# Reordering the cross attention's turned scores, GpSimd's weight remainders and the router's bias in a fused two-layer kernel

## The chip, the cores and the metric

The kernel runs on the 8 cores of one Trainium2 chip. Each core has its own engines: TensorE (PE in the rows; PEld is its weight load), VectorE (DVE), ScalarE (ACT), GpSimd (POOL) and SyncE (SP, which here issues the DMAs). The cores do not talk to each other: each has two of the 16 batch entries and reads all of the weights. The metric is the device time of the slowest core in microseconds (us), as a median over several executions.

## What is computed

Two layers, each an attention-like block and a mixture of experts, on x of 16 x 128 tokens x 256 features. Every block adds its result, times tanh of a gate, to x:

```python
x = x + tanh(g_xattn[0]) * L0_xattn(layernorm(x), ctx)      # depool: decayed pick of context rows + projection
x = x + tanh(g_ffn[0])   * L0_ffn(layernorm(x))             # 8 experts, top 2, silu-gated, hidden 1024
x = x + tanh(g_xattn[1]) * L1_xattn(layernorm(x), ctx)      # cross attention, 16 heads of 64
x = x + tanh(g_ffn[1])   * L1_ffn(layernorm(x))             # latent attention, router, 8 experts, gelu, hidden 512
```

The two parts that the change touches are the cross attention and the routers (the router's bias is `router_b` in the second layer, `bg` in the first):

```python
sim = einsum('bhid,bhjd->bhij', q * DH**-0.5, k)            # k has one null key in front
attn = softmax(sim); out = attn @ v                         # v has one null value in front
...
probs = softmax(mla_out @ router_w + router_b)              # second layer: top 2 of 8
gate_logits = x @ Wg + bg                                   # first layer: top 2 of 8
```

## The kernel before

Each core holds its 2 x 128 tokens in on-chip memory all the way. The weights stream in from HBM in 38 chunks of 1 MB (class `Stream`). For accuracy every fp32 weight is split into a bf16 high part, which ScalarE makes (L215), and a bf16 remainder, the "low part", which GpSimd makes for most chunks in four pieces of 128x512 (L222, `W.low`). Every product is then three bf16 passes. Activations are split in the same way on ScalarE and VectorE.

Each engine has one program, written out by hand, and runs it in that order; semaphores tie the engines together. No scheduler is in it. So a step that waits holds back all that stands behind it on its engine.

The stages of a core, by the trace's time: set-up and the first block until 33 us, the first layer's experts (L919 up, L938 down) until 174 us, the cross attention until 221 us, the latent attention until 245 us, the router and the second layer's experts until the end.

**Cross attention** (class `Cross`). For each of the two batch entries b, TensorE makes the scores with queries as rows (`scores`, L1142), and VectorE takes the largest of each head (`largest`, L1272), joins it with the null key's score (`maxima`, L1284), copies the negated maxima to fp32 (L1288) and forms the null key's difference (L1289). TensorE turns the maxima (`turn_maxima`, L1152), ScalarE copies them to bf16 (`copy_maxima`, L1220), and TensorE makes the scores once more with keys as rows (`turned_scores`, L1165), adding the negated maxima by a selection matrix (L1168). ScalarE takes the exponentials of each bank twice, as bf16 and as fp32 (`exps`, L1231 and L1232), VectorE makes their remainder (`exps_low`, L1297), and TensorE sums rows and multiplies with the values (`values`, L1180 and L1187). VectorE then adds the null value's share and divides (`normalise`, L1303 to L1311, and L1101 for the last half); GpSimd makes the null value's share (`null_values`, L1095) and the other divisions (`divide_on_pool`, L1101). A turn, a projection and two layer norms follow (L1198 to L1341).

**GpSimd in this stage** makes the low parts of chunks 31 to 34 (`REST` is 31: these are weights of experts 1 to 4 of the second layer, and that of chunk 33 also frees the buffer into which chunk 37 is loaded), with the attention's steps between them.

**Fillers.** `keep_clock(bank, n)` issues n matmuls of 128x512 on ones into a bank that nobody reads (L145), so that TensorE is not idle.

**Routers** (class `Gate`). For each batch entry `logits` puts the bias into the bank by a matmul of one row in fp32 (L741), then adds six small matmuls (L745). In the second layer VectorE copies the logits (L758), takes the largest (L759) and subtracts it (L760); ScalarE takes the exponential (L773), loads the table of the next function (L139) and starts on the experts' activations (L959, L963).

Of the kernel before, what the change touches and what calls it, by code (L numbers as in the profile page):

```python
# [17 lines left out]
ALU = mybir.AluOpType  # L18
AX = mybir.AxisListType
# [4 lines left out]
NT = BATCH // NCORES  # L24
T = NT * P
D = 256
KD = D // P
CTX = 512
KC = CTX // P
E = 8  # L30
# [663 lines left out]
class Gate:  # L694
# [35 lines left out]
    def split(self, dve):  # L730
# [2 lines left out]
        dve.wait_ge(self.s_split, 1)  # L733
        dve.tensor_tensor(self.w[:, 1, :, :], self.wraw[:, :, :], self.w[:, 0, :, :], ALU.subtract).then_inc(self.s_split, 1)

    def logits(self, pe):
        pe.wait_ge(self.s_split, 2)
        pe.wait_ge(self.s_w, 32)
        for b in range(NT):
            out = self.S.ps[:, self.bank, b * E:b * E + E]  # L740
            pe.matmul(out, self.S.ones_row[:, :], self.brow[:, :], start=True, stop=False)  # L741
            n = 0
            for wp, ap in PASSES:
                for k in range(KD):
                    mm = pe.matmul(out, self.S.zt[:, ap, k, b * P:b * P + P],  # L745
                                   self.w[:, wp, k, :], start=False, stop=(n == 3 * KD - 1))
                    n += 1
        mm.then_inc(self.s_lg, 1)

# [3 lines left out]
    def shifted(self, dve):  # L753

        logits = self.S.ps[:, self.bank, 0:NT * E].rearrange("p (t e) -> p t e", e=E)
        dve.wait_ge(self.s_lg, 1)
        if self.top_of_probs:
            self.S.link(dve.tensor_copy(self.lg[:, :, :], logits))  # L758
            self.S.link(dve.tensor_reduce(self.top[:, :], self.lg[:, :, :], AX.X, ALU.max))  # L759
            dve.tensor_tensor(self.pr[:, :, :], self.lg[:, :, :], self.row(self.top[:, :]), ALU.subtract).then_inc(self.s_sub, 1)  # L760
        else:
            dve.tensor_copy(self.lg[:, :, :], logits).then_inc(self.s_sub, 1)
            dve.wait_ge(self.s_sub, 1)
            self.S.link(dve.tensor_reduce(self.val[:, 0, :], self.lg[:, :, :], AX.X, ALU.max))
# [887 lines left out]
def build(nc, A, out):  # L1652
    with Scope(nc, "g") as g:
        stage = lambda name: Prefixed(g, name)
        S = Shared(nc, stage("sh"))
        W = Stream(stage("ws"), A)
        n0 = Norm(S, stage("n0"), 0)
        nx, n2 = Norm(S, stage("nx"), 3, n0.z), NormEach(S, stage("n2"), (0, 4), n0.z)
        gate0 = Gate(S, stage("g0"), W, A["L0_ffn_Wg"], A["L0_ffn_bg"], A["L0_ffn_b2"], 2, False, 1.0, 1)
        gate1 = Gate(S, stage("g1"), W, A["L1_ffn_router_w"], A["L1_ffn_router_b"], A["L1_ffn_b2"], 3, True, 0.3, 6)  # L1660
# [4 lines left out]
        cross = Cross(S, stage("xa"), A, W, kv, nx)  # L1665
# [13 lines left out]
        REST = AHEAD + 3 * E  # L1679
# [26 lines left out]
        @block.gpsimd  # L1706
        def _(pool):
            dp.consts(pool)
            gate0.consts(pool)
            gate1.consts(pool)  # L1710
            for i in range(AHEAD):
                if not W.on_vector(i):
                    W.low(pool, i)
            for e in range(E):
                for i in batch(e):
                    if not W.on_vector(i):
                        W.low(pool, i)
                if e == 0:
                    cross.consts(pool)
                if e == 1:  # L1720
                    la.consts(pool)
                if e >= 2:
                    for n in range(2 * (e - 2), min(2 * (e - 1), la.PIECES)):
                        la.split_piece(pool, n)
            pool.wait_ge(nx.s_lo, 1)
            for i in range(REST, REST + 3):
                W.low(pool, i)
            for b in range(NT):
                cross.null_values(pool, b)
            W.low(pool, REST + 3)  # L1730
            for b in range(NT):
                for half in range(2 if b < NT - 1 else 1):
                    cross.divide_on_pool(pool, b, half)
            pool.wait_ge(n2.s_lo, NT)
            for i in range(REST + 4, Stream.N):
                W.low(pool, i)
# [102 lines left out]
        @block.tensor  # L1839
        def _(pe):  # L1840
            pe.wait_ge(S.s_consts, Depool.CONSTS)
            dp.turn_columns(pe)
            dp.sum_lengths(pe)
            dp.count_hits(pe)
            dp.sum_steps(pe)
            kv.turn(pe)
            dp.turn_tokens(pe)
            dp.turn_weights(pe)
            dp.spread_rows(pe)
            S.keep_clock(pe, 7, 4)  # L1850
            kv.keys(pe, 0, low=False)
            dp.products(pe)
            kv.keys(pe, 1, low=False)
            n0.turn(pe)
            biases.turn(pe, COLB)
            kv.keys(pe, 0, low=True)
            kv.keys(pe, 1, low=True)
            pe.wait_ge(n0.s_lo, 1)
            gate0.logits(pe)
            for n in range(N0 + LAG):  # L1860
                if n == 1:
                    pe.wait_ge(gate0.s_sub, 1)
                    pe.wait_ge(biases.s_cols, 2)
                if n < N0:
                    ffn0.up(pe, n)
                if n == N0:
                    kv.values(pe, 0)
                if n == LAG:
                    pe.wait_ge(kv.s_klo, 1)
                if n == 4:  # L1870
                    pe.wait_ge(kv.s_klo, 4)
                if n >= LAG:
                    ffn0.down(pe, n - LAG)
                if n == 6:
                    gate0.turn_weights(pe)
                if n == 8:
                    gate0.biases(pe)

            kv.values(pe, 1)
            pe.wait_ge(ffn0.s_y, NT * (E - 1))  # L1880
            kv.values(pe, 2, 0)
            nx.turn(pe)
            kv.values(pe, 2, 1)
            kv.values(pe, 3)
            cross.queries(pe)
            pe.wait_ge(kv.s_vlo, 4)
            cross.null_scores(pe, 0)
            for half in range(2):
                cross.scores(pe, 0, half)
            cross.null_scores(pe, 1)  # L1890
            for half in range(2):
                cross.scores(pe, 1, half)
            cross.turn_maxima(pe, 0)
            S.keep_clock(pe, 0, 2)
            cross.turned_scores(pe, 0, 0)
            cross.turn_maxima(pe, 1)
            cross.turned_scores(pe, 0, 1)
            cross.turned_scores(pe, 1, 0)
            cross.values(pe, 0, 0)
            cross.turned_scores(pe, 1, 1)  # L1900
            cross.values(pe, 0, 1)
            cross.values(pe, 1, 0)
            S.keep_clock(pe, 3, 7)
            cross.values(pe, 1, 1)
            cross.turn_outputs(pe, 0)
            S.keep_clock(pe, 7, 3)
            cross.project(pe, 0)
            cross.turn_outputs(pe, 1)
            la.biases(pe, 0)
            cross.project(pe, 1)  # L1910
            la.biases(pe, 1)
            la.value_biases(pe)
            n2.turn(pe, 0)
            S.keep_clock(pe, 3, 4)
            la.project(pe, 0)
            n2.turn(pe, 1)
            S.keep_clock(pe, 3, 2)
            la.scores(pe, 0)
            la.project(pe, 1)
            S.keep_clock(pe, 4, 2)  # L1920
            la.turn_maxima(pe, 0)
            S.keep_clock(pe, 4, 2)
            la.turned_scores(pe, 0, 0)
            la.scores(pe, 1)
            la.turned_scores(pe, 0, 1)
            pe.wait_ge(la.s_mx, 1)
            S.keep_clock(pe, 4, 4)
            la.turn_maxima(pe, 1)
            S.keep_clock(pe, 4, 2)
            for half in range(2):  # L1930
                la.turned_scores(pe, 1, half)
            for half in range(2):
                la.values(pe, 0, half)
            la.out_biases(pe)
            la.values(pe, 1, 0)
            la.turn_outputs(pe, 0)
            la.values(pe, 1, 1)
            la.output(pe, 0)
            la.turn_outputs(pe, 1)
            la.output(pe, 1)  # L1940

            S.keep_clock(pe, 3, 5)
            pe.wait_ge(la.s_lo, 1)
            gate1.logits(pe)
            for n in range(N1 + LAG):
                if n < N1:
                    ffn1.up(pe, n)
                if n == 6:
                    gate1.turn_weights(pe)
                if n >= LAG:  # L1950
                    ffn1.down(pe, n - LAG)
                if n == 8:
                    gate1.biases(pe)
# [149 lines left out]
```

## Time and profile before

| What | us |
|---|---|
| median of the runs shown | 297.65 |
| lowest and highest of the runs shown | 296.72, 318.18 |
| the profiled execution's own time | 298.72 |
| its span on the slowest core (core 3) | 297.0 |
| the spans of the other seven cores | 292.8 to 295.9 |
| busy on core 3: PE, PEld, DVE, ACT, POOL | 268.2, 222.1, 193.0, 186.7, 165.6 |

The profiled execution has a span of 297.0 us from the first to the last instruction of core 3 and a time of 298.72 us; 1.72 us lie outside of the span. All times of instructions are those of core 3, from the start of its span. A busy PE includes the fillers and the overlap of pipelined matmuls.

### The profile page before, as it was taken

To read this page: it belongs to the slowest core of one execution; us is meant where nothing else is said; L and a number is where in the kernel's file an instruction comes from. 1 tells how busy PE (TensorE), PEld (TensorE's weight loads), DVE (VectorE), ACT (ScalarE), POOL (GpSimd) and SP (SyncE) were. 2 spreads that over 40 slices of the span, in tenths; PEclk is the share of its full clock that TensorE was granted. 3 is DMA by queue.
4 is the path that set the end of the run, shared out by engine and by line. 5 is a ranking of instruction groups with operands and counts; after the bars stand their busy time and mean duration, and the time that the engine had idled before them with its cause. 6 is when DMAs were issued, how large, how long until landed. Compare 5 with 4: busy or idle time off the path is not lost. (4 is left out here: it accounts for less than half of the span.)

```text
span 297.0 us, 6662 instructions; the slowest of 8 cores (292.8 to 297.0 us)
## 1 busy us (share of the span) xinstructions
PE 268.2 (90%) x2713; PEld 222.1 (75%) x2713; DVE 193.0 (65%) x373; ACT 186.7 (63%) x320; POOL 165.6 (56%) x177
## 2 busy tenths in 40 slices
PE   1896787999999899999999999869999889999993
PEld 1685576878888788888888766747787566888882
DVE  3758569899477967474644835888588743764443
ACT  2765736959767568585858666657526755974550
POOL 3083686496999996969697707878105000470000
PEclk9999879799999999999999999998999768999998
DMA  6999985877677186658584740750000000000001
GB/s 183 255 262 311 319 203 173 217 221 243 200 253 241 46 291 194 231 156 239 173 266 162 258 165 1 231 197 2 2 2 0 2 3 0 3 2 0 2 0 36
DMA packets 24971, 42.66 MB, mean 144 GB/s; under 512 B 1842, under 2 KB 17260, under 8 KB 24940
## 3 DMA queue, kind: packets, MB, share of 16 engines
q1 hardware_dynamic: 24780, 42.10, 46.6%
q8 instruction: 21, 0.34, 0.5%
q10 hardware_dynamic: 160, 0.14, 0.1%
q14 instruction: 10, 0.08, 0.1%
HBM read 41.97 MB, written 0.26 MB: 142 GB/s over the span
## 5 line engine op out<-in xcount | busy, mean ns | idle before, releaser
L222 POOL TENSOR_TENSOR g_ws_split<-g_ws_raw,g_ws_split 128x512 bf16<-128x512 f32 x104 | 128.4, 1269 | 84.1 <-ACT g_ws_split L215 63.2
L919 PE MATMUL banks<-g_sh_zt,g_ws_split 128*128 128x256 bf16 x960 | 115.0, 276 | 6.3 <-DVE g_e_hg L979 3.8
L919 PEld LDWEIGHTS banks<-g_sh_zt,g_ws_split 128*128 128x128 bf16 x960 | 94.3, 99 | 20.1 <-DVE g_e_hg L979 5.3
L215 ACT ACTIVATE g_ws_split<-g_ws_raw 128x1024 bf16<-128x1024 f32 x72 | 72.0, 1055 | 3.6 <-DMA g_ws_raw<-in_L_xattn_Wkv 3.6
L938 PE MATMUL banks<-g_ws_split,g_e_hg 128*128 128x256 bf16 x576 | 71.5, 276 | 0.7 <-DVE g_e_hg L979 0.7
L938 PEld LDWEIGHTS banks<-g_ws_split,g_e_hg 128*128 128x128 bf16 x576 | 56.8, 99 | 8.3 <-issue 1.0
L979 DVE TENSOR_TENSOR g_e_hg<-banks,g_e_hg 128x512 bf16<-128x512 f32 x48 | 33.0, 688 | 31.3 <-ACT g_e_hg L963 31.1
L973 DVE SCALAR_TENSOR_TENSOR banks<-banks,g_eb_col,g_e_acted 128x256 f32<-128x256 f32 x64 | 28.2, 486 | 26.8 <-PE banks L919 26.8
L963 ACT ACTIVATE g_e_hg<-banks 128x512 bf16<-128x512 f32 x48 | 28.6, 596 | 22.5 <-DVE banks L973 22.0
L957 ACT ACTIVATE g_e_acted<-banks,g_eb_col 128x256 f32<-128x256 f32 x64 | 26.9, 472 | 19.9 <-PE banks L919 19.8
L222 DVE TENSOR_TENSOR g_ws_split<-g_ws_raw,g_ws_split 128x2048 bf16<-128x2048 f32 x10 | 24.7, 2466 | 0.1
L959 ACT ACTIVATE banks<-banks,g_eb_col 128x256 f32<-128x256 f32 x32 | 13.0, 444 | 13.1 <-PE banks L919 13.1
L989 DVE SCALAR_TENSOR_TENSOR g_sh_x<-banks,g_g_cw,g_sh_x 128x256 f32<-128x256 f32 x32 | 13.9, 476 | 4.8 <-PE banks L938 4.8
L222 POOL TENSOR_TENSOR g_ws_split<-g_ws_split 128x512 bf16<-128x512 f32 x8 | 11.0, 1410 | 7.2 <-ACT g_ws_split L215 7.2
L550 PE MATMUL banks<-kx_ctxT,g_ws_split 128*128 128x256 bf16 x96 | 12.7, 297 | 0.5 <-ACT g_ws_split L215 0.5
L145 PE MATMUL banks<-g_sh_ones 128*128 128x512 bf16 x37 | 11.7, 439 | 0.8 <-DVE g_la_mx L1614 0.8
L550 PEld LDWEIGHTS banks<-kx_ctxT,g_ws_split 128*128 128x128 bf16 x96 | 10.0, 107 | 3.3 <-issue 0.8
L139 ACT ACT_TABLE_LOAD x7 | 9.0, 1283 | 3.4 <-issue 3.3
L567 PE MATMUL banks<-g_ws_split,kx_ctxT 128*128 128x512 bf16 x48 | 10.8, 379 | 0.0
L567 PEld LDWEIGHTS banks<-g_ws_split,kx_ctxT 128*128 128x128 bf16 x48 | 4.7, 97 | 5.0
L145 PEld LDWEIGHTS banks<-g_sh_ones 128*128 128x128 bf16 x37 | 3.9, 112 | 4.1 <-issue 1.6
L1626 DVE TENSOR_TENSOR g_xa_pt<-banks,g_xa_pt 128x512 bf16<-128x512 f32 x8 | 5.2, 685 | 1.7 <-ACT banks L1589 1.7
(274 smaller groups left out, 304.6 us busy)
## 6 DMA issues: line engine op xcount, KB each, us to landing
g_ws_raw<-in_L_ffn_W SPq DMA_DIRECT2D x22, 1024.0 KB, 6.4
g_ws_raw<-in_L_ffn_w SPq DMA_DIRECT2D x16, 512.0 KB, 4.2
g_ws_raw<-in_L_xattn_Wkv SPq DMA_DIRECT2D x4, 1024.0 KB, 8.4
g_ws_split<-in_L_ffn_W SPq DMA_DIRECT2D x2, 1024.0 KB, 20.8
g_ws_raw<-in_L_xattn_Wq SPq DMA_DIRECT2D x1, 1024.0 KB, 5.5
g_ws_raw<-in_L_xattn_Wout SPq DMA_DIRECT2D x1, 1024.0 KB, 5.9
dp_ctx<-in_ctx SPq DMA_DIRECT2D x1, 512.0 KB, 6.2
g_sh_x<-in_x SPq DMA_DIRECT2D x1, 256.0 KB, 2.7
```

Of the source, the lines that this page charges most:

```text
L145: pe.matmul(self.ps[:, bank, :], self.ones[:, 0:P], self.ones[:, :], start=True, stop=True)
L215: act.activation(self.split[:, i % self.SPLIT, 0, cols], self.source(i)[:, cols], ACT.Copy).then_inc(self.s_high, 1)
L222: last = eng.tensor_tensor(self.split[:, i % self.SPLIT, 1, cols], self.source(i)[:, cols], self.split[:, i % self.SPLIT, 0, cols], ALU.su ...
L550: mm = pe.matmul(self.S.ps[:, bank, (m % 2) * T:(m % 2 + 1) * T], self.stream.part(Stream.KEYS + i, wp, 2)[:, j, m * P:m * P + P], self.ct ...
L567: mm = pe.matmul(self.S.ps[:, self.VBANKS[q], :], self.ctxT[:, ap, k, b * P:b * P + P], self.stream.part(Stream.VALUES + k // 2, wp, 2)[:, ...
L919: mm = pe.matmul(self.S.ps[:, bank, i * T:(i + 1) * T], self.in_weights(which, wp)[:, k, m * P:m * P + P], self.S.zt[:, ap, k, :], start=( ...
L938: mm = pe.matmul(self.S.ps[:, self.YB[e % 2], b * D:(b + 1) * D], self.hg[:, n % self.SLOTS, ap, i * T + b * P:i * T + (b + 1) * P], self. ...
L957: act.activation(dst, src, ACT.Silu, bias=self.bcol[:, 0, col:col + 1]).then_inc(self.s_act, 1)
L963: act.activation(self.hg[:, n % self.SLOTS, 0, :], self.product_bank(n), ACT.Copy).then_inc(self.s_hi, 1)
L973: dve.scalar_tensor_tensor(out=self.product_bank(n)[:, cols], in0=self.product_bank(n)[:, cols], scalar=self.bcol[:, 1, col:col + 1], in1= ...
L979: dve.tensor_tensor(self.hg[:, n % self.SLOTS, 1, :], self.product_bank(n), self.hg[:, n % self.SLOTS, 0, :], ALU.subtract).then_inc(self. ...
L989: dve.scalar_tensor_tensor(out=S.x[:, b, :], in0=S.ps[:, self.YB[e % 2], b * D:(b + 1) * D], scalar=self.gate.cw[:, b, e:e + 1], in1=S.x[: ...
```

## The change

Three things are written in another order, and one small step is taken out.

In the cross attention TensorE now makes both halves of the turned scores of batch 0 before it turns the maxima of batch 1. A wait for the first `largest` of batch 1 (`s_mx` 3) and three and two fillers into bank 4 stand around that turn.

GpSimd now makes the low part of chunk 33 after `null_values`, and that of chunk 34 after the three divisions.

The routers' bias matmuls stand in a function of their own, `spread_bias`, which TensorE runs ahead of its wait for the normalised tokens. In the second layer they stand ahead of the fillers, of which there are now four and not five. VectorE no longer copies the logits of the second layer, but reads them from the bank.

```diff
+    def spread_bias(self, pe):
+        pe.wait_ge(self.s_w, 32)
+        for b in range(NT):
+            pe.matmul(self.S.ps[:, self.bank, b * E:b * E + E], self.S.ones_row[:, :], self.brow[:, :],
+                      start=(b == 0), stop=False, skip_group_check=True)
+
     def logits(self, pe):
         pe.wait_ge(self.s_split, 2)
-        pe.wait_ge(self.s_w, 32)
         for b in range(NT):
             out = self.S.ps[:, self.bank, b * E:b * E + E]
-            pe.matmul(out, self.S.ones_row[:, :], self.brow[:, :], start=True, stop=False)
...
         if self.top_of_probs:
-            self.S.link(dve.tensor_copy(self.lg[:, :, :], logits))
-            self.S.link(dve.tensor_reduce(self.top[:, :], self.lg[:, :, :], AX.X, ALU.max))
-            dve.tensor_tensor(self.pr[:, :, :], self.lg[:, :, :], self.row(self.top[:, :]), ALU.subtract).then_inc(self.s_sub, 1)
+            self.S.link(dve.tensor_reduce(self.top[:, :], logits, AX.X, ALU.max))
+            dve.tensor_tensor(self.pr[:, :, :], logits, self.row(self.top[:, :]), ALU.subtract).then_inc(self.s_sub, 1)
...
             pool.wait_ge(nx.s_lo, 1)
-            for i in range(REST, REST + 3):
+            for i in range(REST, REST + 2):
                 W.low(pool, i)
             for b in range(NT):
                 cross.null_values(pool, b)
-            W.low(pool, REST + 3)
+            W.low(pool, REST + 2)
             for b in range(NT):
                 for half in range(2 if b < NT - 1 else 1):
                     cross.divide_on_pool(pool, b, half)
+            W.low(pool, REST + 3)
             pool.wait_ge(n2.s_lo, NT)
...
+            gate0.spread_bias(pe)
             pe.wait_ge(n0.s_lo, 1)
             gate0.logits(pe)
...
             S.keep_clock(pe, 0, 2)
-            cross.turned_scores(pe, 0, 0)
+            for half in range(2):
+                cross.turned_scores(pe, 0, half)
+            pe.wait_ge(cross.s_mx, 3)
+            S.keep_clock(pe, 4, 3)
             cross.turn_maxima(pe, 1)
-            cross.turned_scores(pe, 0, 1)
+            S.keep_clock(pe, 4, 2)
             cross.turned_scores(pe, 1, 0)
...
-            S.keep_clock(pe, 3, 5)
+            gate1.spread_bias(pe)
+            S.keep_clock(pe, 3, 4)
             pe.wait_ge(la.s_lo, 1)
             gate1.logits(pe)
```

TensorE in the cross attention, before, at the turn of batch 1's maxima (L1152 turns `g_xa_nmx`; L1165 and L1168 are turned scores, here the last of batch 0's first half and the first of its second):

```order
L1165 MATMUL banks<-g_xa_qt,g_kv_kt 128x128 x6
L1168 MATMUL banks<-g_xa_nmxT,g_xa_sel 128x128 x2
L1152 MATMUL banks<-g_sh_ident,g_xa_nmx 128x128 [waits g_xa_nmx]
L1165 MATMUL banks<-g_xa_qt,g_kv_kt 128x128 [waits g_xa_sel,g_xa_nmxT]
L1165 MATMUL banks<-g_xa_qt,g_kv_kt 128x128 x5
```

The same place in the changed kernel, where the lines are three higher (the two rows at the top end batch 0's second half, and the turned scores at the bottom are batch 1's):

```order
L1168 MATMUL banks<-g_xa_qt,g_kv_kt 128x128 x6
L1171 MATMUL banks<-g_xa_nmxT,g_xa_sel 128x128 x2
L145 MATMUL banks<-g_sh_ones 128x512 [waits g_xa_mx]
L145 MATMUL banks<-g_sh_ones 128x512 x2
L1155 MATMUL banks<-g_sh_ident,g_xa_nmx 128x128 [waits g_xa_nmx]
L145 MATMUL banks<-g_sh_ones 128x512 x2
L1168 MATMUL banks<-g_xa_qt,g_kv_kt 128x128 [waits g_xa_sel,g_xa_nmxT]
```

The second half of batch 0's turned scores no longer stands behind the wait for batch 1's maxima.

GpSimd in the cross attention, before (L222 are the pieces of low parts, L1095 the null values, L1101 the divisions):

```order
L222 TENSOR_TENSOR g_ws_split<-g_ws_raw,g_ws_split 128x512 x20
L1095 TENSOR_TENSOR g_xa_o<-g_xa_pn,g_xa_nv 128x1024 x2
L222 TENSOR_TENSOR g_ws_split<-g_ws_raw,g_ws_split 128x512 x4
L1101 TENSOR_TENSOR g_xa_o<-g_xa_o,g_xa_rsum 128x512 x3
L222 TENSOR_TENSOR g_ws_split<-g_ws_raw,g_ws_split 128x512 x12
```

And in the changed kernel:

```order
L222 TENSOR_TENSOR g_ws_split<-g_ws_raw,g_ws_split 128x512 x16
L1098 TENSOR_TENSOR g_xa_o<-g_xa_pn,g_xa_nv 128x1024 x2
L222 TENSOR_TENSOR g_ws_split<-g_ws_raw,g_ws_split 128x512 x4
L1104 TENSOR_TENSOR g_xa_o<-g_xa_o,g_xa_rsum 128x512 x3
L222 TENSOR_TENSOR g_ws_split<-g_ws_raw,g_ws_split 128x512 x16
```

Four pieces (one chunk) moved from ahead of the null values to behind them, and four from ahead of the divisions to behind them.

TensorE at the second router, before (L1566 is the latent attention's output, L741 the bias, L745 the logits, L919 the first expert):

```order
L1566 MATMUL banks<-g_la_aoT,g_la_ow 128x128
L145 MATMUL banks<-g_sh_ones 128x512 x5
L741 MATMUL banks<-g_g_brow,g_sh_ones_row 128x8 [waits g_g1_w,g_g1_split,g_la_lo]
L745 MATMUL banks<-g_g_w,g_sh_zt 128x8 x6
L741 MATMUL banks<-g_g_brow,g_sh_ones_row 128x8
L745 MATMUL banks<-g_g_w,g_sh_zt 128x8 x6
L919 MATMUL banks<-g_sh_zt,g_ws_split 128x256 [waits g_ws_lowp]
```

And in the changed kernel:

```order
L1569 MATMUL banks<-g_la_aoT,g_la_ow 128x128
L739 MATMUL banks<-g_g_brow,g_sh_ones_row 128x8 [waits g_g1_w]
L739 MATMUL banks<-g_g_brow,g_sh_ones_row 128x8
L145 MATMUL banks<-g_sh_ones 128x512 x4
L749 MATMUL banks<-g_g_w,g_sh_zt 128x8 [waits g_g1_split,g_la_lo]
L749 MATMUL banks<-g_g_w,g_sh_zt 128x8 x11
L922 MATMUL banks<-g_sh_zt,g_ws_split 128x256 [waits g_ws_lowp]
```

Both bias matmuls moved ahead of the fillers and of the wait for the tokens (`g_la_lo`), and one filler is gone.

## Rows read from the trace of the kernel before

**Rows 1.** Stretches of core 3: busy us (instructions) by engine, granted clock, DMA share, GB/s.

```profile
190.00:195.00 5.00, 3.44 (x91) 2.66 (x91) 4.87 (x8) 2.52 (x5) 4.51 (x4) 1.00 0.71 212
200.00:205.00 5.00, 5.00 (x135) 4.61 (x132) 3.96 (x8) 4.45 (x10) 5.00 (x5) 0.75 0.02 3
```

**Rows 2.** Chain that ended last, cross attention: start us, us on the chain, what.

```profile
191.73 1.04 DVE g_xa_nmxb L1284 x2
192.86 0.92 issue
193.78 1.14 DVE g_xa_dn L1289
...
197.22 0.26 DVE g_xa_nmxb L1284 x2
...
197.50 0.24 DVE g_xa_nmx L1288
```

**Rows 3.** GpSimd in order of time: start us, us, line, operation, idle before.

```profile
190.38 4.51 POOL L222 TENSOR_TENSOR g_ws_split<-g_ws_raw,g_ws_split 128x512 bf16<-128x512 f32 x4 [0.95 <-ACT g_ws_split L215]
195.25 1.93 POOL L1095 TENSOR_TENSOR g_xa_o<-g_xa_pn,g_xa_nv 128x1024 f32<-128x1024 f32 x1 [0.36 <-ACT g_xa_pn L1224]
...
200.49 4.50 POOL L222 TENSOR_TENSOR g_ws_split<-g_ws_raw,g_ws_split 128x512 bf16<-128x512 f32 x4
...
212.54 1.06 POOL L1101 TENSOR_TENSOR g_xa_o<-g_xa_o,g_xa_rsum 128x512 f32<-128x512 f32 x1 [4.97 <-DVE g_xa_o L1311]
```

**Rows 4.** ScalarE in order of time, cross attention.

```profile
195.72 0.60 ACT L1231 ACTIVATE g_xa_pt<-banks 128x512 bf16<-128x512 f32 x1 [0.55 <-PE banks L1168]
...
198.15 0.28 ACT L1220 ACTIVATE g_xa_nmxT<-banks 128x128 bf16<-128x128 f32 x1 [0.34 <-PE banks L1152]
...
199.15 0.60 ACT L1231 ACTIVATE g_xa_pt<-banks 128x512 bf16<-128x512 f32 x1 [0.62 <-PE banks L1168]
...
203.36 0.60 ACT L1231 ACTIVATE g_xa_pt<-banks 128x512 bf16<-128x512 f32 x1 [0.52 <-PE banks L1168]
```

**Rows 5.** VectorE in order of time, cross attention and its norms.

```profile
194.84 2.34 DVE L1272 TENSOR_REDUCE g_xa_mx<-banks 128x8 f32<-128x1024 f32 x2
...
200.27 0.69 DVE L1297 TENSOR_TENSOR g_xa_pt<-banks,g_xa_pt 128x512 bf16<-128x512 f32 x1 [1.26 <-ACT banks L1232]
...
204.23 0.17 DVE L1303 TENSOR_TENSOR g_xa_rsum<-banks,g_xa_pn 128x16 f32<-128x16 f32 x1 [0.67 <-PE banks L1180]
...
213.10 1.05 DVE L1101 TENSOR_TENSOR g_xa_o<-g_xa_o,g_xa_rsum 128x512 f32<-128x512 f32 x1
...
217.46 0.48 DVE L1341 SCALAR_TENSOR_TENSOR g_sh_x<-g_n_z,g_xa_rstd,g_sh_x 128x256 f32<-128x256 f32 x1
```

**Rows 6.** TensorE in order of time, cross attention.

```profile
191.78 0.85 PE L1142 MATMUL banks<-g_kv_kt,g_xa_qt 64*128 64x128 bf16 x24 [0.28 <-DVE g_xa_nnull L1267]
193.91 0.33 PE L1152 MATMUL banks<-g_sh_ident,g_xa_nmx 128*128 128x128 f32 x1 [1.29 <-DVE g_xa_nmx L1288]
...
194.61 0.34 PE L1165 MATMUL banks<-g_xa_qt,g_kv_kt 64*128 64x128 bf16 x6
...
197.78 0.33 PE L1152 MATMUL banks<-g_sh_ident,g_xa_nmx 128*128 128x128 f32 x1 [2.10 <-DVE g_xa_nmx L1288]
```

**Rows 7.** Chain that ended last, second layer: latent attention and router.

```profile
232.70 1.42 PE banks L145 x4
...
244.59 2.13 PE banks L145 x5
246.72 0.41 PE banks L741 x2
...
247.96 0.19 DVE g_g_lg L758
...
254.05 1.31 PE banks L919 x12
```

**Rows 8.** Around the second router, in order of time: VectorE's L1637.

```profile
245.26 0.69 DVE L1637 TENSOR_TENSOR g_sh_zt<-banks,g_sh_zt 128x512 bf16<-128x512 f32 x1 [2.90 <-ACT g_sh_zt L1597]
```

More of the change, by code:

```diff
@@ L745, in logits @@
                     mm = pe.matmul(out, self.S.zt[:, ap, k, b * P:b * P + P],
-                                   self.w[:, wp, k, :], start=False, stop=(n == 3 * KD - 1))
+                                   self.w[:, wp, k, :], start=False, stop=(n == 3 * KD - 1), skip_group_check=True)
                     n += 1
```

## The prediction, made before the changed kernel was run

> **What bounds the kernel now.** I began with the page's busy shares (TensorE 90% of the span), then read the stretches, because such a share is an average. The reader is to see in [rows 1] that the cross attention isn't bound by TensorE: from 190 to 195 us it is busy 3.44 of 5.00, while VectorE is busy 4.87 and GpSimd 4.51. From 200 to 205 us TensorE is busy all the time, but at a granted clock of 0.75 on average. Next I read the chain of waits, where the stage is a hand-over from engine to engine, and last each engine in order of time, to see what each row waited for.
>
> The chain's rows name the trouble [rows 2]. The two L1284 of batch 0 take 1.04 us; batch 1's two take 0.26. Inside of batch 0's L1288 the chain shows 0.92 us of "issue", where batch 1's takes 0.24 in all, and L1289 takes 1.14. All three work on a few elements. In that time GpSimd makes a low part in four pieces, 190.38 to 194.89 [rows 3], so a piece takes 1.13 and pieces end at 191.51, 192.64, 193.76 and 194.89. The slow rows end at 192.77, about 193.8 and 194.92: each ends within 0.13 us of a piece's end. So a VectorE step of this kind that finds GpSimd in a piece waits for the piece, then runs, at once. The Trainium skill ("SBUF — State Buffer", section "Who interferes with whom") says that a VectorE instruction with two inputs in SBUF, and some copies, share a port pair with GpSimd as an exclusive lock; the trace agrees, with 1.04 against 0.26.
>
> TensorE pays for it twice: 1.29 us before it turns batch 0's maxima and 2.10 before batch 1's [rows 6]. In the second wait stand not only batch 1's steps but also the other half of batch 0's turned scores, which needs nothing of batch 1.
>
> **Part 1, GpSimd's chunk 33 behind the null values, and the turned scores ahead.** With chunk 33 gone from 190.38 to 194.89, GpSimd has nothing to do from 189.4 until batch 0's null share is there. L1284 starts at 191.73 as before; batch 1's pair needs 0.28 from start to start of L1288, and that 0.24 [rows 2], so batch 0's maxima are ready at 192.25, not 193.8. TensorE is in the last scores then (191.78 + 0.85 = 192.63 [rows 6]), so it turns the maxima at about 192.6 and not at 193.91: 1.3 us earlier. From the turn to the first turned scores were 0.70 us (194.61 - 193.91), and these and the exponentials move by the same 1.3: ScalarE's first exponential from 195.72 [rows 4] to 194.4.
>
> ScalarE's row of exponentials then had three holes: 0.34 before batch 1's maxima, 0.62 and 0.52 for turned scores [rows 4]. They close if everything it waits for is early. VectorE's two reductions of batch 1 (2.34 us [rows 5]) now start at about 192.3 and end at 194.6, the maxima follow by 195.2. One lock may still hit them: the null values of batch 0 take 1.93 us on GpSimd [rows 3] and will now run from about 193.4 to 195.3, in which L1284 of batch 1 wants to start. That makes the maxima 195.75 at worst; ScalarE is in batch 0's first four exponentials until about 196.4 in any case, and copies them then. So this costs nothing. The new wait for `s_mx` 3 is for the first of the two reductions, over at 193.5; TensorE comes to it at about 195.2. Behind it on TensorE stand the fillers, the turn, batch 1's scores: none is held. The five added fillers (some 0.21 us each, half of the 0.43 that a filler takes at the low clock, 2.13 for five [rows 7]) lie in front of ScalarE's copy and are hidden by it.
>
> What is late next is VectorE. ScalarE's second group starts at 194.4 + 2.0 (four passes) + 0.35 (copy and null share) = 196.75 instead of 199.15: 2.4 us earlier. VectorE's remainders of that group, which began at 200.27 after 1.26 of waiting for ScalarE [rows 5], move by the same 2.4 and then run back to back; its 0.67 us of waiting for the row sums (204.23 [rows 5]), which TensorE made late at the low clock, closes as well. 2.4 + 0.67 = **3.1 us**. ScalarE by itself allows 1.32 + 0.34 + 0.62 + 0.52 = 2.8 at its last exponential, and VectorE has a normalisation to do in between, so ScalarE isn't in the way.
>
> On GpSimd, chunk 33 now runs from about 198.7 to 203.2 and the first division is wanted at about 202.4. The division ends at 204.2, the second at 205.3; TensorE wants these for its turn at about 205.7. This hides it with 0.4 us to spare. SyncE's last load, of chunk 37, waits for chunk 33 and starts some 8 us later; only the second layer's experts need it, some 50 us on.
>
> **Part 2, GpSimd's chunk 34 behind the divisions.** Before, it ran from 200.49 to 205.0 [rows 3], beside VectorE steps that read the banks and weren't slowed. Now it starts where the last division ends, 213.60 in the old times, and two VectorE steps with both inputs in SBUF lie there: L1101 and L1341 [rows 5]. L1101 already waits for the division: of its 1.05 us 0.50 lie before 213.60. Since VectorE goes first at a piece's end (above), it ends at 214.15 as before, and the pieces end at 215.28, 216.40, 217.53 and 218.66. L1341 starts at 217.46, so it waits 0.07 us. This is a near miss: if pieces end 0.1 us earlier, it waits for a whole piece. Bounds: 0 to 1.1 us for L1341, and up to 3.4 if L1101 and the scaling behind L1341 are hit too. I take **0.1**, from the rows' own ends.
>
> The Trainium skill (same page and section) says that whichever starts first holds the pair for the whole instruction. By that, a division followed at once by a piece could keep L1101 out for 1.1 us more; the sum would then be 1.1 us worse.
>
> **Part 3, the router's bias.** In the first router TensorE goes through the same 14 matmuls in another order and waits for nothing between them: nothing. In the second, VectorE's L1637 ends the tokens at 245.95 [rows 8], but TensorE is in its fillers until 246.72 [rows 7]. So TensorE's own queue sets the end, and moving the bias ahead of the fillers (0.41 [rows 7]) only changes the order; leaving out one filler gives 2.13 / 5 = 0.43 us. The bias costs the same ahead as behind, between 0.3 and 0.5 each at either clock. VectorE's copy is gone: 0.19 us and its link, **0.2** [rows 7]. Reading the bank instead adds nothing that I can see in rows (L1303 reads a bank in 0.17 [rows 5]). Behind it, ScalarE's exponential, table load and first activations follow one on another, so the gain goes through. Together **0.63**.
>
> **Sum.** 3.1 + 0.63 - 0.1 = 3.6 us, against the profiled execution's 298.72: 295.1. That execution lies 1.07 above the median of the runs, 297.65, so the forecast is **294.0 us**. Two per cent, about what a measurement of this kernel can tell from no change, are 6.0 us.
>
> **The rivals.**
>
> GpSimd's chunk 34 takes the port in the norms (0.20). For it: L1341 misses a piece by 0.07 us, and GpSimd's rows are rough. Against it: VectorE went first each time in [rows 2]. One piece costs 1.1, three 3.4: 295.1 to 297.4. It is also where the Trainium skill's rule of the first to start, above, would lead.
>
> TensorE's clock falls all the same (0.10). Before, it stood at 0.75 on average from 200 to 205 [rows 1], after the wait of 2.10 us. In the changed kernel such a wait is gone, but if the clock falls at another place, the turned scores and row sums take twice as long and VectorE waits: about 1.7 us, 295.7.
>
> It also helps later (0.09). The latent attention's fillers (1.42 for four [rows 7]) ran at the low clock. If the stage comes to meet the high clock there, these take 0.7 less, and the turned scores behind them about as much again: 1.4 less, 292.6.
>
> The lock isn't what GpSimd's move opens (0.04). Then the maxima stay late, and only the new order of the turned scores (0.6 of ScalarE's hole and the 0.67 of VectorE) and the router's 0.63 remain: 295.8.
>
> Slower than before (0.04): one filler less and the bias in front leave TensorE's clock low when the second layer's experts begin. Twelve matmuls take 1.31 us there [rows 7], at the low clock twice that. All of the gain is gone after 2.8 such groups, 34 matmuls; with 48 matmuls 5.2 us are lost and 3.6 won: 299.2. Against it: experts keep TensorE dense, and before, the clock was high again by the time they began.
>
> **How the numbers follow.** The forecast itself has 0.53, and reaches from 293.0 to 295.0 by the runs' own scatter (296.72 to 298.72). The range from 292.0 to 296.7 takes in the clock's two cases, one and two pieces of GpSimd, and the lost lock; outside lie a third piece, the slower case and a gain of both kinds. Faster by over 2%, below 291.7, needs the high clock in the latent attention and the whole of part 1: 0.07. Slower by over 2% needs 9.6 us of loss in the experts' first groups, more than seven of them at the low clock: 0.02. Within: 0.91.
>
> **What would show it.** L1284, L1288 and L1289 of batch 0 (three lines lower in the new text) at 0.26, 0.24 and 0.17; TensorE's two waits at the maxima under 0.5 us; ScalarE's exponentials without holes; the granted clock at full between 190 and 205 us; L1101 and L1341 at 1.05 and 0.5 (1.1 more would be the first rival); four fillers and no wait before the logits. It would be wrong if the time saved in the cross attention came back as a longer wait at the divisions, or if the low clock moved on rather than vanished.

## The result: about 1.3 us faster, a third of the forecast

| | median, us | runs |
|---|---|---|
| before | 297.27 | 17 |
| changed | 296.06 | 17 |
| ratio | 0.9956, 95% interval 0.9936 to 0.9976 | |

The forecast was 294.0, a gain of 3.6 us. The measured time lies in the range that was given, near its upper end. Here and below, the ratios leave disturbed executions out and the medians don't. The profiled execution took 295.25 us, with a span of 293.5 us on core 2, whose rows follow.

The eight cores reach the cross attention at different times (its first L1275, L1272 before, starts between 184 and 189 us), and which of them ends last changes from one execution to the next. So below I count from that instruction on every core, and take the mean over the eight. One profiled execution of each kernel gives, to the start of a step where nothing else is said:

| us from the first `largest` to | before | changed | gained so far |
|---|---|---|---|
| batch 1's row sums (L1183) | 18.16 | 14.74 | 3.42 |
| end of the first residual (L1344) | 28.83 | 26.26 | 2.57 |
| last matmul of batch 0's projection (L1499) | 34.63 | 32.75 | 1.88 |
| end of the latent attention's output (L1569) | 55.13 | 53.14 | 1.99 |
| first down projection of the experts (L941) | 62.96 | 61.16 | 1.80 |
| last instruction | 107.37 | 105.72 | 1.65 |

3.42 us were gained in the cross attention; 0.85 were lost at the residual, 0.69 in the projection, and 0.20 in the router, where a gain of 0.63 was expected. The 1.65 that stay agree with the measured 1.3 (0.7 to 1.9).

**What was gained.** VectorE in order of time (start us, us, line):

```profile
189.04 0.24 DVE L1287 SCALAR_TENSOR_TENSOR g_xa_nmxb<-g_xa_mx,g_xa_nnull 128x8 bf16<-128x8 f32 x2
189.32 0.23 DVE L1291 CAST g_xa_nmx<-g_xa_nmxb 128x128 f32<-128x128 bf16 x1
189.46 0.17 DVE L1292 TENSOR_TENSOR g_xa_dn<-g_xa_nmxb,g_xa_nnull 128x16 f32<-128x16 bf16 x1
...
191.93 0.79 DVE L1287 SCALAR_TENSOR_TENSOR g_xa_nmxb<-g_xa_mx,g_xa_nnull 128x8 bf16<-128x8 f32 x2
```

Batch 0's steps took 1.04, 0.92 of a hole and 1.14 in [rows 2]; they are now at 0.24, 0.23 and 0.17. Batch 1's L1287 is held instead, by the null values (below, 190.69 to 192.62): it takes 0.79. TensorE and ScalarE:

```profile
189.87 0.33 PE L1155 MATMUL banks<-g_sh_ident,g_xa_nmx 128*128 128x128 f32 x1
...
193.11 0.27 PE L1155 MATMUL banks<-g_sh_ident,g_xa_nmx 128*128 128x128 f32 x1
```

```profile
193.68 0.28 ACT L1223 ACTIVATE g_xa_nmxT<-banks 128x128 bf16<-128x128 f32 x1
193.83 0.22 ACT L1227 ACTIVATE g_xa_pn<-g_xa_dn 128x16 f32<-128x16 f32 x1
193.93 0.60 ACT L1234 ACTIVATE g_xa_pt<-banks 128x512 bf16<-128x512 f32 x1
```

No row has a bracket, which would give the idle time before it: the waits of 1.29 and 2.10 us at the turns [rows 6] and ScalarE's holes [rows 4] are gone, and the held L1287 costs nothing. The stretches of core 2 (columns as in [rows 1]) show the clock:

```profile
195.00:200.00 5.00, 4.75 (x144) 4.17 (x141) 4.84 (x10) 4.98 (x11) 5.00 (x5) 1.00 0.01 3
...
215.00:220.00 5.00, 4.89 (x50) 4.28 (x49) 3.28 (x9) 1.37 (x4) 0.00 (x0) 0.66 0.01 3
...
240.00:245.00 5.00, 5.00 (x30) 3.34 (x31) 1.58 (x4) 1.08 (x3) 0.00 (x0) 0.50 0.00 0
```

In the cross attention it stays at the high level, 2.4 GHz, on all eight cores, where it fell to 1.2 GHz on all of them before (0.75 on average in [rows 1]). But now it falls in the projection.

**What was lost, first place.** GpSimd, then VectorE, then TensorE around the divisions and norms:

```profile
190.69 1.93 POOL L1098 TENSOR_TENSOR g_xa_o<-g_xa_pn,g_xa_nv 128x1024 f32<-128x1024 f32 x1 [3.94 <-ACT g_xa_pn L1227]
...
206.49 1.06 POOL L1104 TENSOR_TENSOR g_xa_o<-g_xa_o,g_xa_rsum 128x512 f32<-128x512 f32 x1 [3.92 <-DVE g_xa_o L1314]
207.50 4.95 POOL L222 TENSOR_TENSOR g_ws_split<-g_ws_raw,g_ws_split 128x512 bf16<-128x512 f32 x4
```

The first and the last of these four pieces by themselves:

```profile
207.50 1.60 POOL L222 TENSOR_TENSOR g_ws_split<-g_ws_raw,g_ws_split 128x512 bf16<-128x512 f32 x1
...
211.30 1.15 POOL L222 TENSOR_TENSOR g_ws_split<-g_ws_raw,g_ws_split 128x512 bf16<-128x512 f32 x1
```

```profile
207.04 1.05 DVE L1104 TENSOR_TENSOR g_xa_o<-g_xa_o,g_xa_rsum 128x512 f32<-128x512 f32 x1
...
211.40 1.33 DVE L1344 SCALAR_TENSOR_TENSOR g_sh_x<-g_n_z,g_xa_rstd,g_sh_x 128x256 f32<-128x256 f32 x1
```

```profile
212.46 1.06 PE L1479 MATMUL banks<-g_la_ones_row,g_la_brow 1*128 1x128 bf16 x16
213.36 0.38 PE L1487 MATMUL banks<-g_la_brow,g_la_ones_row 1*128 1x128 bf16 x4
214.44 0.44 PE L678 MATMUL banks<-g_sh_ident,g_n_z 128*128 128x128 f32 x2 [0.70 <-DVE g_n_z L672]
214.71 1.03 PE L145 MATMUL banks<-g_sh_ones 128*128 128x512 bf16 x4
215.85 4.48 PE L1499 MATMUL banks<-g_sh_zt,g_la_wqk 128*128 128x128 bf16 x48
```

L1344 took 0.48 in [rows 5]. Here it takes 1.33 on every core: the last of chunk 34's pieces begins at 211.30, 0.10 before it, and ends at 212.45. TensorE, done with matmuls of one row, then waits 0.70 us for the first norm. On four of the eight cores (0, 2, 5, 6) the clock is at the low level soon after, on core 2 from 215.90 to 219.31, and the projection's first 48 matmuls take 3.4 to 4.3 us from first to last start instead of 2.63; below this is called a slow projection.

**Second place.** The chain through the router:

```profile
239.76 1.22 PE banks L1569 x4
240.98 0.95 PE banks L739 x4
241.93 1.82 PE banks L145 x4
243.74 0.30 PE banks L749 x12
244.04 5.26 PE banks L922 x36
249.30 1.31 PE banks L941 x12
```

Before, the clock was low from 4.5 us ahead of the end of the output to 2.3 us behind it (240.05 to 246.88, the end at 244.59 [rows 7]); now from 4.6 ahead to 5.6 behind (236.38 to 246.62). All eight cores show this: 6.8 us before, 10.2 now. So the experts' first 36 matmuls begin at the low clock, and the chain stays on TensorE. Before, it left TensorE at the logits for VectorE's copy (247.96 in [rows 7]) and ScalarE.

### The profile page after: what moved, and what is told of

Its sections match the earlier page's. It is cut to its first block and busy times, and to the rows that moved or that the text cites. A ratio compares the mean times of both kernels' runs of the same rounds, so it can differ in the third digit from the quotient of the medians.

```text
span 293.5 us, 6669 instructions; the slowest of 8 cores (289.7 to 293.5 us)
## 1 busy us (share of the span) xinstructions
PE 268.0 (91%) x2717; PEld 222.6 (76%) x2717; DVE 189.0 (64%) x372; ACT 186.0 (63%) x320; POOL 166.0 (57%) x177
## 5 line engine op out<-in xcount | busy, mean ns | idle before, releaser
L222 POOL TENSOR_TENSOR g_ws_split<-g_ws_raw,g_ws_split 128x512 bf16<-128x512 f32 x104 | 128.9, 1274 | 77.5 <-ACT g_ws_split L215 59.1
L941 PE MATMUL banks<-g_ws_split,g_e_hg 128*128 128x256 bf16 x576 | 70.9, 274 | 0.0
L941 PEld LDWEIGHTS banks<-g_ws_split,g_e_hg 128*128 128x128 bf16 x576 | 56.8, 99 | 7.2
L222 DVE TENSOR_TENSOR g_ws_split<-g_ws_raw,g_ws_split 128x2048 bf16<-128x2048 f32 x10 | 23.8, 2377 | 0.1
L222 POOL TENSOR_TENSOR g_ws_split<-g_ws_split 128x512 bf16<-128x512 f32 x8 | 11.0, 1409 | 7.8 <-ACT g_ws_split L215 7.8
L145 PE MATMUL banks<-g_sh_ones 128*128 128x512 bf16 x41 | 12.7, 428 | 0.8 <-DVE g_la_mx L1617 0.8
L1499 PEld LDWEIGHTS banks<-g_sh_zt,g_la_wqk 128*128 128x128 bf16 x96 | 7.0, 116 | 0.7 <-DVE g_sh_zt L691 0.6
L1499 PE MATMUL banks<-g_sh_zt,g_la_wqk 128*128 128x128 bf16 x96 | 7.3, 251 | 0.1
```

The lines of the kernel that those rows point to most:

```text
L145: pe.matmul(self.ps[:, bank, :], self.ones[:, 0:P], self.ones[:, :], start=True, stop=True)
L222: last = eng.tensor_tensor(self.split[:, i % self.SPLIT, 1, cols], self.source(i)[:, cols], self.split[:, i % self.SPLIT, 0, cols], ALU.su ...
L941: mm = pe.matmul(self.S.ps[:, self.YB[e % 2], b * D:(b + 1) * D], self.hg[:, n % self.SLOTS, ap, i * T + b * P:i * T + (b + 1) * P], self. ...
L1499: mm = pe.matmul(self.qk_out(b, i, g), self.wqk[:, wp, k, i, g * P:(g + 1) * P], S.zt[:, ap, k, b * P:b * P + P], start=False, stop=(n == ...
```

## Experiments

Each is a change of one of the two kernels; ratios are to the kernel before on the same chip, with 95% intervals. Where an expectation speaks of marks or means, they are those of the table above.

**Chunk 34 later still.** GpSimd then has no piece to make when L1344 runs.

```diff
-            W.low(pool, REST + 3)
             pool.wait_ge(n2.s_lo, NT)
+            W.low(pool, REST + 3)
```

> The changed kernel, but GpSimd makes chunk 34's low part behind its wait for the latent attention's tokens, not ahead of it. Theory: chunk 34's pieces held the first residual step (L1344, 1.33 us against 0.48) for 0.85 us, TensorE then waited 0.70 us for the turn, and that wait brought its clock down in the latent projection on cores 0, 2, 5 and 6 (projection 3.4 to 4.3 us against 2.63). So L1344 falls to 0.48, all eight projections take 2.63, the first output matmuls come 0.85 us sooner on all cores, and the kernel is 1.0 to 2.0 us faster than the changed one (about 294.5). Rival (the clock falls because the cross attention is 3.4 us shorter, whatever the gap): L1344 falls to 0.48, but about half of the cores keep a projection of over 3.3 us, and the gain is 0.85 us at most.

Ratio 0.9910 (0.9879 to 0.9942), 294.86 us. The chain on its slowest core:

```profile
211.53 0.50 DVE g_sh_x L1344
...
215.18 2.87 PE banks L1499 x48
...
222.33 0.94 DVE g_la_nmx L1623
...
227.89 0.96 DVE g_la_nmx L1623
```

L1344 is at its old length, TensorE no longer waits there, and the projection takes 2.63 on all eight cores. The mean from first `largest` to the end is 104.75, 1.0 under the changed kernel. Part is given back: the pieces, later now, hold both of the latent attention's L1623 (0.94 and 0.96; in the kernel before batch 1's took 0.17). On three cores the low stretch at the router is 17.1 us here.

**Only the gap filled.** L1344 stays held, but TensorE gets three fillers to do.

```diff
+            S.keep_clock(pe, 3, 3)
             n2.turn(pe, 0)
```

> The changed kernel with three more fillers on TensorE ahead of the turn of the latent attention's first tokens, in the 0.70 us in which it waits; L1344 is still held. Theory: L1344 stays at 1.33, the turn starts when it did (the fillers take 0.64 us at the high clock), but the clock no longer falls there: all eight projections at 2.63. The slowest core gains the 0.8 to 1.6 us that the low clock cost on half of the cores. Rival (not the gap): projections of over 3.3 us on about half of the cores as before, time within 0.3 us of the changed kernel.

Ratio 0.9891 (0.9861 to 0.9921), 294.50 us. TensorE on its slowest core:

```profile
214.77 0.38 PE L1487 MATMUL banks<-g_la_brow,g_la_ones_row 1*128 1x128 bf16 x4
215.08 0.82 PE L145 MATMUL banks<-g_sh_ones 128*128 128x512 bf16 x3
215.85 0.44 PE L678 MATMUL banks<-g_sh_ident,g_n_z 128*128 128x128 f32 x2
216.12 1.03 PE L145 MATMUL banks<-g_sh_ones 128*128 128x512 bf16 x4
217.26 2.85 PE L1499 MATMUL banks<-g_sh_zt,g_la_wqk 128*128 128x128 bf16 x48
```

L1344 takes 1.33 to 1.34 as in the changed kernel, and yet no core has a slow projection. So the projection's loss hangs on TensorE's wait, and VectorE's delay alone does not bring it. The mean to the end is 104.48.

**The bias back behind the fillers**, with five of them; VectorE's copy stays away.

```diff
-            gate1.spread_bias(pe)
-            S.keep_clock(pe, 3, 4)
+            S.keep_clock(pe, 3, 5)
             pe.wait_ge(la.s_lo, 1)
+            gate1.spread_bias(pe)
```

> The changed kernel with the second router's TensorE order put back: five fillers, then the wait, then both biases and the logits (VectorE's copy stays out). Theory: the bias ahead of the fillers put about 0.95 us of almost no work on TensorE where the fillers stood, and the clock came back one stretch later on all eight cores (10.2 us low against 6.8). Put back, the last low stretch is 6.8 us on all cores, from the end of the output to the first expert's down product it takes 7.5 to 7.8 us instead of 7.8 to 8.2, and the kernel is 0.3 to 0.9 us faster than the changed one. Rival (the long stretch comes from what lies ahead of the router): the stretch stays at 10.2 us, and the kernel is 0.2 to 0.5 us slower for its extra filler.

Ratio 0.9932 (0.9903 to 0.9962), 295.98 us. The chain on its slowest core:

```profile
243.49 2.05 PE banks L145 x5
245.53 0.54 PE banks L739 x4
246.07 0.40 PE banks L749 x12
...
250.91 1.47 PE banks L941 x12
```

The last stretch at the low clock is 6.8 us again on all eight cores; it ends at 245.31, ahead of the experts. From the end of the output to the first down projection the mean is 7.43, against 8.02 changed and 7.82 before; the experts' first 36 matmuls take 4.09 us there, and the chain goes by VectorE and ScalarE again. (Five cores had the slow projection in this execution.)

**Five fillers, the bias still ahead.** Is it the missing filler?

```diff
             gate1.spread_bias(pe)
-            S.keep_clock(pe, 3, 4)
+            S.keep_clock(pe, 3, 5)
```

> The changed kernel with five fillers at the second router instead of four, the bias still ahead of them. If the missing filler alone kept the clock low, the last stretch is 6.8 us again on all or most cores; if the bias in front does it (theory), it stays at 10.2 us on most cores and the logits come 0.43 us later, so the kernel is up to 0.4 us slower than the changed one.

Ratio 0.9963 (0.9939 to 0.9986), 296.91 us. Of the chain on its slowest core:

```profile
241.14 0.95 PE banks L739 x4
...
244.63 5.17 PE banks L922 x36
```

The low stretch is 10.2 us on four cores and 17 on four, and the way to the down projection 8.35. So it is the bias's place and not the filler. From the last run to this one only that place differs, with a slow projection on five cores in each: the means to the end are 105.5 and 106.5.

**Both mended.** All of GpSimd's rest waits for the latent attention's maxima, and the bias is behind five fillers as above.

```diff
-            W.low(pool, REST + 3)
-            pool.wait_ge(n2.s_lo, NT)
-            for i in range(REST + 4, Stream.N):
+            pool.wait_ge(la.s_nmx, NT)
+            for i in range(REST + 3, Stream.N):
```

> The changed kernel with both faults taken out: GpSimd makes the low parts of chunks 34 and 35 only after both maxima of the latent attention are negated (so that it holds neither the residual step nor that attention's maxima), and the second router's TensorE order is put back (five fillers, then biases and logits). Theory: against the changed kernel 0.85 us from the residual step, about 0.77 from the latent maxima (L1623, 0.94 against 0.17), all projections at 2.63, a last low stretch of 6.8 us, and 0.5 to 0.7 us in the router. From the first largest to the residual's end 25.4 us, to the end of the output 50.6 to 51.5, to the end of the kernel 102 to 103.5 (107 before): 292.5 to 294, ratio about 0.985. Rival (the gain in the cross attention is given back by the clock wherever the waits are): stretches to the end stay at 104 to 107, ratio at or above 0.991.

Ratio 0.9827 (0.9774 to 0.9880), 294.58 us against 298.67 on that chip. The way from output to down projection is 7.0 to 7.9 on seven cores and 9.0 on core 7, whose low stretch is 13.7 us; the other seven have 6.8. The mean to the end is 103.3.

**The bias much earlier.** GpSimd as in the last one; the bias stands behind the output's own biases, in a bank of its own, and the five fillers go to another bank. (The expectation of this kernel's second run, further below, puts it ahead of the latent attention's scores; in the program it stands behind them, ahead of batch 1's values.)

```diff
+            gate1.spread_bias(pe)
...
-            gate1.spread_bias(pe)
-            S.keep_clock(pe, 3, 4)
+            S.keep_clock(pe, 7, 5)
```

> The one before, but the router's bias is spread long ahead of its tokens, behind the latent output's own biases, into bank 3, with five fillers in bank 7 and nothing but the logits behind them. If the bias just in front of the fillers was at fault and not its being early, the last low stretch stays at 6.8 us on most cores, from the end of the output to the first down product it takes about 0.5 us less than in the one before (6.8 to 7.1 us), and the time is 0.3 to 0.6 us below it. Rival (any step taken from behind the fillers lengthens the low stretch): 10.2 us low, 7.6 us or more to the down product.

Ratio 0.9843 (0.9788 to 0.9899), 294.64 us: no other time than the last one's. The way from output to down projection is 6.3 to 7.0 us on all cores, with a low stretch of 6.8 on five and 10.2 on three. So the expected shorter way came, and the expected shorter time did not show.

**Each half of part 1 alone**, on the kernel before: TensorE's order of the turned scores, then GpSimd's two moves.

> The kernel before with TensorE's new order of the turned scores alone (GpSimd and the router as before). Theory: the maxima of batch 0 stay held by GpSimd (L1284 pair 1.04 us), so from the first largest to the last row sums only the hole ahead of the second half of the scores closes: 16.2 to 17.5 us instead of 18.15 (14.7 in the changed kernel); ratio 0.994 to 0.998. Rival (the new order brings most of it): under 15.5 us.

> The kernel before with GpSimd's two moves alone. Theory: the maxima of batch 0 are free (pair at 0.26 us) and batch 1's come 2.5 us earlier, so most of the cross attention's gain is here: 14.7 to 15.7 us to the last row sums; the residual step is held (1.33 us) as in the changed kernel, and some cores have a projection of over 3.3 us; the last low stretch stays at 6.8 us. Ratio 0.99 to 0.996. Rival (the new order of the scores is needed for it): over 16.5 us.

Scores alone: 0.9961 (0.9935 to 0.9988). GpSimd alone: 0.9979 (0.9954 to 1.0005), above the 0.990 to 0.996 that I expected, and not clear of no gain. The chains, scores first:

```profile
192.01 1.03 DVE g_xa_nmxb L1284 x2
193.06 0.07 DVE g_xa_nmx L1288
...
194.05 1.14 DVE g_xa_dn L1289
```

```profile
192.24 0.26 DVE g_xa_nmxb L1284 x2
...
215.05 1.35 DVE g_sh_x L1341
```

With the old GpSimd the maxima stay late, and batch 1's row sums come at 16.51 (1.65 gained); with the new one they are early, at 15.19 (2.97 gained), and L1341 is held. Together it was 3.42, so much of the two gains is the same. GpSimd's moves then lose 0.85 at L1341, and two cores have the slow projection, so that the smaller gain of the scores is worth as much at the end (105.34 against 105.78).

**The changed kernel, the mended one, the router alone and the early bias side by side**, on one chip, another than those above. The router alone is part 3 of the change on the kernel before.

> The changed kernel once more, so that it, the mended kernel and the kernel before stand on one chip. From the first largest of the cross attention to the end the cores took 105.7 us on average in the profile of after, against 107.4 before. My theory (the metric is moved by what the average core gains there): 1.3 to 1.7 us faster than before, ratio 0.994 to 0.996. The rival, that the chip decides and the earlier ratio was a matter of that chip: 3 us or more, 0.990 or less.

> Both moves mended (chunk 34 and the rest behind the latent attention's maxima, the bias back behind the fillers), once more beside the changed kernel. Theory: the two losses were what the changed kernel gave back, 2.4 us on the average core, so 2 to 3.5 us under the changed kernel on the same chip, ratio to before about 0.986. Rival (the losses lie elsewhere): within 1 us of the changed kernel.

> The kernel before with the router's part of the change alone: bias ahead of four fillers in the second layer, no copy of the logits, bias ahead of the wait in the first layer. The prediction's step: 0.63 us faster, from the end of the latent attention's output to the first down projection of the experts 7.2 instead of 7.8. My theory now: the two bias matmuls run at the low clock, the last stretch of low clock becomes 10.2 us or more instead of 6.8, output to down projection 7.9 to 8.4, and the time is the same or up to 0.6 us longer.

> The bias spread earlier, ahead of the latent attention's scores, and five fillers in another bank; GpSimd as in the mended kernel. In its one profile the way from the output to the first down projection was 6.3 to 7.0 us, against 7.0 to 9.0 in the mended kernel with the bias behind the fillers. If that holds, 0.5 to 0.9 us under the mended kernel; if it was the one execution, the same time as that.

| | median, us | ratio | mean to the end | output to down projection |
|---|---|---|---|---|
| before | 297.65 | | | |
| changed | 296.14 | 0.9957 (0.9931 to 0.9983) | 105.94 | 8.03 |
| both mended | 293.08 | 0.9859 (0.9824 to 0.9895) | 103.49 | 7.89 |
| router alone | 297.90 | 1.0015 (0.9992 to 1.0038) | 107.22 | 7.98 |
| bias early | 292.89 | 0.9844 (0.9803 to 0.9885) | 102.53 | 6.85 |

The changed kernel's gain is the same on this chip, the mended kernel is 3.1 us under it, and both mended versions beat it and the kernel before. The router by itself gains nothing. Its chain, and that of the early bias:

```profile
243.40 0.95 PE banks L739 x4
244.34 1.82 PE banks L145 x4
246.16 0.30 PE banks L749 x12
246.46 5.07 PE banks L922 x36
```

```profile
240.19 2.13 PE banks L145 x5
242.32 0.31 PE banks L749 x12
...
247.07 1.47 PE banks L941 x12
```

The early bias leaves the way at 6.7 to 6.9 on all cores, with a low stretch of 6.8 us on seven. In the mended kernel two cores took 9.0 and 9.1 there, with low stretches of 13.7 us, which is about half of the difference between the two means (7.89 and 6.85); on the other six it took 6.9 to 7.8. What puts these cores there isn't settled, and between the two versions' times no difference is shown.

## Why the prediction was wrong

**Part 1 held**, in its mechanism and its size: 3.1 forecast, 3.42 found. The locked steps, the two turns, the null values that hold batch 1's L1287 at no cost, the holes of ScalarE and the granted clock are all as stated. The rival that the lock isn't what GpSimd's move opens is refuted by GpSimd alone, whose L1284 are at 0.26.

**Part 2 failed**, the step "so it waits 0.07 us ... I take 0.1". It was 0.85, on all cores of every kernel that has chunk 34 right behind the divisions. I had let chunk 34's first piece begin where VectorE's L1101 ends and take 1.13 from there. It ended at 209.11, 1.02 after L1104's end: it was already issued at 207.50, and all that it still waited for was L1104's end. The third piece so ended 0.14 earlier against the division than I counted, and the fourth was 0.10 us ahead of L1344. That VectorE goes first held for L1104, which was issued at 207.04, ahead of the piece, and waits when the division ends (1.05 as before); it is no help to a step that comes after a piece has begun. Here the rule of the Trainium skill ("SBUF — State Buffer", section "Who interferes with whom"), whoever starts first keeps the pair for the whole instruction, is what L1344 shows with its 1.33. I had named this as a rival, at one piece or 1.1 us, with 0.20.

**What hung on it was not in any term.** The delay made TensorE wait 0.70 us behind matmuls of one row, and the clock then fell on about half of the cores: 0.69 us in the mean. That had been put at nothing. Filling the gap took all of this loss away, with L1344 still held; taking the hold away did too. In the five profiles with the hold and the gap 20 of 40 cores had a slow projection, in the nine without none of 72. Why half of the cores escape isn't shown. The rival "the clock falls all the same" looked for it inside the cross attention. But the last sign of being wrong that the prediction names, a low clock that moves on rather than vanishes, is what came. The rival "it also helps later" misread its row: the four fillers of 1.42 us did not all run at the low clock, which on core 3 began at 233.22, 0.52 after the first of them.

**Part 3 failed**, the step "moving the bias ahead of the fillers ... only changes the order". The two bias matmuls cost 0.95 together where 0.41 and 0.31 stood before, within the 0.3 to 0.5 each that they were given, but not the same ahead as behind. From the output's end to the experts' first matmul the mean went from 3.02 to 2.93, a gain of 0.09 and not 0.43. And in the new order the low clock lasts until 5.6 us behind the output instead of 2.3, and the experts' first 36 matmuls run partly at it: from the first of them to the down projection it takes 5.10 in the mean against 4.80, though VectorE's copy is gone. That is the mechanism of the rival on the slower side, at its beginning: together about 0.2 us longer from output to down projection, not 5.2. In all six profiles with the bias right ahead of the fillers the low stretch is 10.2 us or more, on 48 of 48 cores; in the six with it behind them it is 6.8 on 44 of 48 and 13.7 on four. How the place of the bias brings this about isn't shown. "The gain goes through" fell too, since the chain no longer passes by VectorE and ScalarE there. With the bias back, it does, and that way is 0.39 shorter than before; the copy's 0.2 is in it (from the experts' first matmul to the down projection 4.60 against 4.80). The first router's part can't be told from the scatter of the cores' starts.

So the sum was 3.42 - 0.85 - 0.69 - 0.20, with +0.11 between projection and output and -0.15 in the experts, in place of 3.1 - 0.1 + 0.63. The +0.11 goes with one more low stretch of 3.4 us between projection and output, which four cores have before and three in the changed kernel: from the projection's 48th matmul to the output's end it takes 20.6 to 20.8 us with it and 19.9 without, in both. The -0.15 I did not follow.

## What to carry to other kernels

A step that lies within 0.1 us of a lock is not a cost of 0.1: price it at what is left of the piece, up to the whole of it, or move the locking work to where nobody with two inputs in on-chip memory comes by. When a delay is priced, price also the wait that it makes on TensorE, because the lower clock that may follow can cost nearly as much as the delay (0.69 and 0.85 here). Small one-row matmuls are no neutral filling: the order in which they and the fillers stand is to be tried, as here with the fillers first, and not taken as free.

## What the runs showed of the hardware

- A GpSimd piece that was issued at 207.50, while VectorE's L1104 was not done (until 208.09), took 1.60 us and the next three 1.15: the first ended 1.02 after L1104's end. A VectorE step issued 0.10 us after a piece had begun (L1344) took 1.33 instead of 0.48.
- A wait of 0.70 us on TensorE, behind 20 one-row matmuls (1.44 us), was followed by the low clock (1.2 GHz) on 20 of 40 cores; three 128x512 matmuls in that wait (0.82 us) kept the high level on all eight.
- Two fp32 bias matmuls of one row and 8 columns took 0.95 us on the chain at the low clock and 0.54 at the high one. Ahead of four or five fillers they went with a low stretch of 10.2 us or more on 48 of 48 cores, behind five with 6.8 on 44 of 48.
